# Decay exponents of a chunked state-space scan: from a TensorE matmul to rows of sums and a per-partition bias

## The chip, the cores and the metric

One core of one Trainium2 chip runs the whole kernel in one launch. The metric is the device time of an execution in microseconds (us). The kernel before was run three times: 657.72, 658.55 and 658.92 us, median 658.55. Engines are named as the profile names them: PE is TensorE's matmul and PEld its weight load, ACT is ScalarE, DVE is VectorE, POOL is GpSimd, SP issues the DMAs (SPq in the rows).

## The reference

A block with adaptive layer norm: modulation from a condition, layer norm, a Mamba2 layer, a gated residual, a second layer norm, a linear layer with binarized weights, and a second gated residual. The input is (4, 512, 512). The Mamba2 layer is what matters here (its chunk is 128 tokens; the kernel uses chunks of 64, which gives the same sums):

```
xBCzA = einsum('bld,ed->ble', h, in_proj_w)          # 1024 x, 512 B, 512 C, 1024 z, 64 dt
xBC   = silu(causal_conv4(xBCzA[..., :2048]) + bias)
dt    = softplus(xBCzA[..., 3072:])                  # 64 heads
A     = cumsum(-dt) inside a chunk                   # per head and token
Lm[s, z]  = exp(A[s] - A[z])  for z <= s, else 0     # the decay matrix, per head
Y_diag    = (C[s] . B[z]) * Lm[s, z]  applied to x[z]
Y_off     = exp(A[s]) * C[s] . (state at the chunk's start)
state     = exp(A_end) * state + sum_z exp(A_end - A[z]) B[z] x[z]
out   = ((Y_diag + Y_off + D * x / dt) * silu(z)) @ out_proj_w.T
```

`Lm` is computed for all 64 heads in 8 groups of 8 (the 8 heads of a group share B and C). The change is in how the exponent A[s] - A[z] comes about and how its upper triangle is cut away.

## The kernel before

**Tiling.** The main loop has 16 steps (4 pairs of head groups, `gp`, times 4 batches, `b`), each of 4 units; a unit is 128 tokens, that is two chunks of 64, of two head groups (q = 0, 1). Tokens z of both chunks lie on the 128 partitions, and a row of 512 columns holds 8 heads of 64 tokens s. `for v in range(-2, NU)` runs 66 rounds of four slots; in round v different engines work on units v, v+1 and v+2. Each step also projects six tiles of 128 output columns (x, x, B, C, z, z), 12 matmuls of 512 columns each: three half tiles per round, in slots 1 to 3. Three PSUM banks, `A`, take them in turn: ScalarE's `linear` (L1368), VectorE's `convolve` (three taps, L1472), ScalarE's `tanh`, VectorE's `silu`.

**The order of the work** is written out by hand: every engine runs its own list of instructions in order, and semaphores tie them. In round v, with u = v + 2:

- TensorE, slot 0: `diagonal(v)`, `offdiagonal(v)`, `states(v+1)`, `gram(v+1)`; slot 1: a half projection, `turn_x(u)`; slot 2: `decay(u, 0)`, a half projection; slot 3: `decay(u, 1)`, `turn_b(u)`, a half projection. In part of the rounds two weight pieces are turned as well, after slot 3's projection and after `gram`.
- ScalarE, slot 2: `linear` of a tile that ended in slot 1, `exponent(u, 0)`, `spread(u)` (x to SBUF, from `turn_x`), `tanh`; slot 3: `linear` of a tile that ended in slot 2, `exponent(u, 1)`, `copy_b(u)` (B to SBUF, from `turn_b`), `tanh`. Slots 0 and 1: copies of weight pieces, `linear`, `tanh`.
- VectorE, slot 1: state update, `collect(v)` (output of the unit); slot 2: state update, `mix(v+1, 0)`, `mix(v+1, 1)` (exponentials times gram); then `silu` and `convolve` as they are due.
- GpSimd: `weigh(u)`, `fade` of the states, sums and gates of the finished step. SP: all DMAs; at a step's start the output of the last step and the scales of the next, and in each round `load_decays(v+4)`.

`states(v+1)` (L1260) waits for `bt_read`, which `copy_b(v+1)` (L1397) raises, and for `xw_done`, which `weigh` raises behind `spread`. `copy_b(v+1)` stands in ScalarE's slot 3 of round v-1. By the order of the tiles, in rounds v = 4n+1 and 4n+3 a tile ends in slot 1, so that ScalarE's slot 2 begins with its `linear`; in rounds 4n and 4n+2 one ends in slot 2, with its `linear` at slot 3. A `tanh` stands in slot 2 of rounds 4n, 4n+1 and 4n+2. The tile of round 4n+1 is a gate tile (z), whose `linear` has an immediate scale; the others have a per-partition scale and bias.

**The exponent before** (L1222). One matmul of 84 rows, `Lm` (84x128) times `R` (84x512), writes A[s] - A[z] for one head group to PSUM bank `DB`: rows 0 to 63 hold an identity against a triangle of -16384 (the mask), rows 64 to 79 the high and low part of A[z] against -1, rows 80 to 83 ones against A[s] of the two chunks. The constant rows are built at the start (`constant_shapes`, L396, on GpSimd; the memsets at L491 to L493 on VectorE; four copies at L707 and L708 on ScalarE). Per unit four small DMAs (`load_decays`, L1077) bring the other rows from `a_scratch`, where `store_decays` (L360) has put the high and low parts (`decays`, L638, and `low_sums`, L625). `exponent` (L1384) is one activation of 512 columns from `DB` to `M`; it waits for `d_done` of its matmul.

Of the kernel before, what the change touches and what calls it, by code (L numbers as in the profile page):

```python
# [5 lines left out]
F32 = mybir.dt.float32  # L6
# [19 lines left out]
BIG = 16384.0  # L26
# [11 lines left out]

R_NEG, R_POS, R_ALL = 64, 80, 84
# [41 lines left out]
def adaln_kernel(nc, x, w_in, conv_w, conv_b, z_bias, d_skip, w_out, w_ffn, b_ffn, cond, w_mod, out):  # L81
    with ExitStack() as ctx:
# [27 lines left out]
        s.a_d = nc.dram_tensor("a_scratch", (2, NB * NH, L), F32).ap()  # L110
# [75 lines left out]
def first_part(nc, s, outer, x, w_in, conv_w, conv_b, z_bias, d_skip, cond, w_mod):  # L186
# [7 lines left out]
    chunk_on = kept("chunk_on", [P, L])  # L194
# [6 lines left out]
    with ExitStack() as ctx:  # L201
# [16 lines left out]
    konst, kcopy, zeroed = sem("konst"), sem("kcopy"), sem("zeroed")  # L218
# [13 lines left out]
    A_DT, A_SUM, A_END, A_LO = 7, 8, 9, 10  # L232
    B_HI, B_EA, B_CD, B_WE = 1, 2, 3, 4
# [3 lines left out]
    start.d_scr, start.d_dd, start.h_lo, start.w_pool, start.zeroed, start.kcopy, start.we_ev = (  # L237
        d_scr, d_dd, h_lo, w_pool, zeroed, kcopy, we_ev)
# [120 lines left out]

    def store_decays(sp, pb):  # L360

        rows2 = slice(pb * P, pb * P + P)
        hi, sums, ea = (s.chain[:, pb, i, :] for i in (2, 3, 4))
        sp.wait_ge(a_act[pb], B_HI)
        sp.dma_start(s.a_d[0, rows2, :], hi).then_inc(d_scr[pb], 16)
        sp.wait_ge(a_v[pb], A_LO)
        sp.dma_start(s.a_d[1, rows2, :], sums).then_inc(d_scr[pb], 16)
# [5 lines left out]
        sp.wait_ge(d_scr[pb], 5 * 16)  # L373
# [12 lines left out]
    def gpsimd(pool):  # L386
# [9 lines left out]
        def constant_shapes():  # L396
            mrow = stage[0:64, :].rearrange("p (h s) -> p h s", s=Q)
            pool.wait_ge(gpc_half, 1)
            pool.wait_ge(konst, 3)
            pool.affine_select(out=mrow, in_=mrow, compare_op=ALU.is_ge, fill=-BIG,  # L400
                               base=0, pattern=[[0, 2 * HG], [1, Q]], channel_multiplier=-1).then_inc(konst, 1)

            lrow = lstage[0:64, :].rearrange("p (r z) -> p r z", z=Q)
            pool.wait_ge(konst, 4)
            pool.affine_select(out=lrow, in_=lrow, compare_op=ALU.not_equal, fill=1.0,
                               base=0, pattern=[[0, 4], [-1, Q]], channel_multiplier=1).then_inc(konst, 1)

# [13 lines left out]
            pool.wait_ge(konst, 8)
            pool.affine_select(out=odd, in_=odd, compare_op=ALU.is_ge, fill=0.0,
# [1642 lines left out]
```

## Time and profile before

| | |
|---|---|
| median of three runs | 658.55 us |
| the profiled execution | 658.04 us |
| its span | 656.3 us |
| TensorE busy | 612.0 us, 93% of the span |
| VectorE busy | 504.1 us, 77% |
| ScalarE busy | 383.8 us, 58% |
| GpSimd busy | 355.8 us, 54% |
| chain that ended last | TensorE 78%, VectorE 7%, GpSimd 4%, ScalarE 3%, DMA 3% |
| the 128 decay matmuls in that chain (L1227) | 4% |
| DMA | 70.5 MB, 107 GB/s over the span |

A time of the table is the time in which the engine had at least one instruction in flight. Matmuls are pipelined: the mean of one 512-column matmul is some 400 ns, while the next one starts 230 ns after it. So a price on an engine that is never idle is read from start to start of neighbours, not from the duration. The same holds for ScalarE, whose neighbours overlap a little. The chain of waits says which engine the end hung on at each moment; a stretch where an engine idles costs nothing unless the chain passes there.

### The profile page before, as it was taken

How to read it: one execution, taken by the hardware profiler on the slowest of the kernel's cores; microseconds unless marked ns; L12 is line 12 of the kernel's file. 1: busy time of each engine (PE TensorE's matmuls, PEld its weight loads, DVE VectorE, ACT ScalarE, POOL GpSimd, SP SyncE). 2: the span in 40 equal slices, each digit the busy share in tenths (PEclk: the TensorE clock that was granted, in tenths of full speed). 3: DMA queues.
4: the chain of work that ended last, by engine and by line, in shares of the span. 5: the costliest groups of instructions: out<-in, count | busy, mean ns of one | idle time of the engine just before them, and what ended most of it. 6: DMA issues, size and time to landing. Idle time of an engine off the chain costs nothing.

```text
span 656.3 us, 21241 instructions
## 1 busy us (share of the span) xinstructions
PE 612.0 (93%) x8345; PEld 481.2 (73%) x8345; DVE 504.1 (77%) x928; ACT 383.8 (58%) x844; POOL 355.8 (54%) x411
## 2 busy tenths in 40 slices
PE   2788899999999999999999999999997999999995
PEld 1565677787787777878777787787875777888884
DVE  6797799978778787787977778778695566787756
ACT  2788555456465455655545655656664437566565
POOL 4776114347537355554543755547574657766642
PEclk9799999999999999999999999999999999999999
DMA  8734120613221221421222253231325735444411
GB/s 296 224 131 163 39 67 29 203 66 103 67 92 60 83 72 54 148 74 41 70 76 100 88 152 102 70 120 64 97 71 166 224 106 147 137 129 128 129 49 64
DMA packets 59866, 70.52 MB, mean 107 GB/s; under 512 B 13972, under 2 KB 33460, under 8 KB 59256
## 3 DMA queue, kind: packets, MB, share of 16 engines
q1 hardware_dynamic: 59768, 69.17, 33.0%
q8 instruction: 67, 1.10, 0.7%
q14 instruction: 31, 0.25, 0.1%
HBM read 54.45 MB, written 14.70 MB: 105 GB/s over the span
## 4 chain that ended last, share of the span: by engine, by line
PE 78%; DVE 7%; POOL 4%; issue 4%; ACT 3%; DMA 3%; SPq 1%; POOLq 0%; DVEq 0%; ACTq 0%
PE bank L1218 37%; PE bank L1985 12%; PE pair L1283 7%; PE bank L1227 4%; PE bank L2018 4%; PE pair L1256 3%; PE bank L1313 2%; PE bank L1236 2%; PE pair L1269 2%; DVE m_cv L1472 1%; POOL h_lo L435 1%; PE pair L1296 1%; DMA h_lo_place<-y_scratch 1%; PE bank L1245 1%; DVE p_xn L514 1%
## 5 line engine op out<-in xcount | busy, mean ns | idle before, releaser
L1472 DVE SCALAR_TENSOR_TENSOR m_cv<-bank,gpc,m_cv 128x511 f32<-128x511 f32 (+2 forms) x192 | 143.5, 748 | 36.0 <-ACT m_cv L1375 31.5
L1218 PE MATMUL bank<-h_hi,w_hi 128*128 128x512 f32 x384 | 163.2, 425 | 1.6 <-POOL h_lo L435 1.5
L1218 PE MATMUL bank<-h_hi,w_lo 128*128 128x512 f32 x384 | 152.0, 396 | 0.0
L1218 PE MATMUL bank<-h_lo,w_hi 128*128 128x512 f32 x384 | 151.4, 394 | 0.0
L1387 ACT ACTIVATE m_M<-bank 128x512 f32<-128x512 f32 x128 | 76.1, 594 | 65.9 <-PE bank L1227 64.1
L1375 ACT ACTIVATE m_cv<-bank,gpc 128x512 f32<-128x512 f32 x96 | 72.0, 750 | 72.6 <-PE bank L1218 72.1
L1614 POOL TENSOR_TENSOR m_S<-m_S,m_cd 128x128 f32<-128x128 f32 x96 | 40.2, 419 | 126.5 <-DVE m_S L1535 65.4
L1218 PEld LDWEIGHTS bank<-h_hi,w_hi 128*128 128x128 f32 x384 | 73.1, 190 | 22.1 <-issue 3.1
L1604 POOL TENSOR_TENSOR m_Xw<-m_Xp,wend 128x256 f32<-128x256 f32 x64 | 39.8, 622 | 85.4 <-ACT m_Xp L1395 85.4
L1218 PEld LDWEIGHTS bank<-h_hi,w_lo 128*128 128x128 f32 x384 | 72.5, 189 | 16.7
L1502 DVE TENSOR_TENSOR m_M<-m_M,pair 128x512 f32<-128x512 f32 x128 | 81.8, 680 | 0.3 <-issue 0.3
L1218 PEld LDWEIGHTS bank<-h_lo,w_hi 128*128 128x128 f32 x384 | 73.1, 190 | 11.6
L1283 PEld LDWEIGHTS pair<-m_M,m_Xp 64*32 64x32 f32 x4096 | 45.4, 105 | 21.4 <-issue 21.3
L1839 POOL TENSOR_TENSOR t_y_lo<-h_lo_place,t_y_hi 128x1024 fp32r<-128x1024 f32 x16 | 39.1, 2441 | 38.8 <-ACT t_y_hi L1785 34.3
L1382 ACT ACTIVATE bank<-m_cv 128x512 f32<-128x512 f32 x96 | 58.4, 608 | 2.6 <-DVE m_cv L1472 2.6
L1283 PE MATMUL pair<-m_M,m_Xp 64*32 64x64 f32 x4096 | 55.8, 224 | 3.7 <-DVE m_M L1502 3.7
L1227 PE MATMUL bank<-R,Lm 84*128 84x512 f32 x128 | 56.7, 443 | 2.6 <-ACT m_M L1387 2.5
L1985 PE MATMUL bank<-h_hi,t_y_hi 128*128 128x512 f32 x128 | 51.5, 403 | 1.3 <-POOL t_y_lo L1839 1.3
L1985 PE MATMUL bank<-h_hi,t_y_lo 128*128 128x512 f32 x128 | 50.7, 396 | 0.0
L1985 PE MATMUL bank<-h_lo,t_y_hi 128*128 128x512 f32 x128 | 50.7, 396 | 0.0
L1493 DVE SCALAR_TENSOR_TENSOR m_gate<-bank,m_cv 128x512 f32<-128x512 f32 x32 | 22.1, 690 | 34.4 <-ACT bank L1382 34.4
L1625 POOL TENSOR_TENSOR m_t<-m_xs,m_dd 128x512 f32<-128x512 f32 x32 | 40.6, 1292 | 6.7 <-DMA m_dd<-dd_scratch 5.5
(179 smaller groups left out, 1228.9 us busy)
## 6 DMA issues: line engine op xcount, KB each, us to landing
m_ea<-ea_scratch SPq DMA_DIRECT2D x32, 256.0 KB
m_dd<-dd_scratch SPq DMA_DIRECT2D x32, 256.0 KB
y_scratch<-m_t SPq DMA_DIRECT2D x16, 512.0 KB, 3.4
h_lo_place<-y_scratch SPq DMA_DIRECT2D x16, 512.0 KB, 4.5
p_wm<-in_L_wmod_dram SPq DMA_DIRECT2D x6, 1024.0 KB, 6.7
m_wraw<-in_L_attn_in_proj_w_dram SPq DMA_DIRECT2D x18, 256.0 KB, 3.4
w_lo_place<-in_L_attn_input__dram SPq DMA_DIRECT2D x16, 256.0 KB, 4.8
out_dram<-t_o SPq DMA_DIRECT2D x16, 256.0 KB, 2.3
```

The lines of the kernel that those rows point to most:

```text
L1218: ins = pe.matmul(A[k % 3][:, :], w[:, t, kc, :], h[:, n % NB, kc, :], start=(m == 0), stop=(m == 11))
L1227: pe.matmul(DB[:, :], s.Lm[:, u % 2, q, :], s.R[:, u % 2, q, :], start=True, stop=True).then_inc(d_done, 1)
L1283: ins = pe.matmul(YS[32 * j:32 * j + 32, c, q * Q:(q + 1) * Q], Xp[half, u % 2, HG * q + h, :], M[half, u % 2, q, h * Q:(h + 1) * Q], star ...
L1375: act.activation(cv[:, k % 3, :], A[k % 3][:, :], ACT.Identity, scale=scale, bias=bias).then_inc(lin_done, 1)
L1382: act.activation(A[k % 3][:, :], cv[:, k % 3, :], ACT.Tanh).then_inc(tanh_done, 1)
L1387: act.activation(M[:, u % 2, q, :], DB[:, :], ACT.Exp).then_inc(exp_done, 1)
L1472: ins = dve.scalar_tensor_tensor(out=cv[:, k % 3, lag:], in0=A[k % 3][:, 0:L - lag], scalar=s.gpc[:, gp, o:o + 1], in1=cv[:, k % 3, lag:], ...
L1502: dve.tensor_tensor(m, m, g, ALU.mult).then_inc(m_done, 1)
L1604: pool.tensor_tensor(Xw[:, :, :].rearrange("p q (j e d) -> p (q j) e d", e=2, d=HD), src, w, ALU.mult).then_inc(xw_done, 1)
L1614: pool.tensor_tensor(S1[:, c, :].rearrange("p (h d) -> p h d", h=HG), S[:, (m - 1) % 4, :].rearrange("p (h d) -> p h d", h=HG), cd[:, b // ...
L1625: pool.tensor_tensor(t1[:, q, :], xs[:, n % 2, q, :], dd[:, q, :], ALU.mult).then_inc(t1_done, 1)
L1985: ins = pe.matmul(OB[i][:, :], y[:, i, k, :], w[k], start=(k == 0 and m == 0), stop=(k == KI - 1 and m == 2))
```

## The change

- The two decay matmuls per unit, their operands `Lm` and `R`, the constants in them and the semaphore `d_done` are gone. PSUM bank `DB` is no longer used in the loop.
- `load_decays` now brings the row of sums A[s] of a chunk, 1024 numbers for two head groups, to all 64 partitions of the chunk: two DMAs of 64 x 4 KB per unit into `s.T`. Its buffer is free at `exp_done` instead of `d_done`.
- `store_sums` writes these rows, by eight DMAs per block of two batches, as soon as the sums are there; `store_decays` comes after the first loads and is shorter.
- -A[z] is the bias: `less_turn` turns the sums (four TensorE transposes per block, into `DB`), `less_copy_first` (VectorE) and `less_copy_second` (ScalarE) negate them into `s.less`.
- `exponents(u, q)` is eight activations of 128x64, SBUF to SBUF, each with the bias of its head; `spread(u)` now comes before `exponents(u, 0)`.
- The mask is now a product: VectorE's new `mask(v+1)` multiplies gram by a triangle of ones in PSUM, before the state update of slot 2. The exponentials above the diagonal can be large, so `mix` takes the minimum with 1 first (one instruction as before).
- At the start the constants of the old matmul are not built any more; `chunk_on`, which the scan of the sums reads, has moved into two free rows of `chain`.

```
-            def decay(u, q):
-                if q == 0:
-                    pe.wait_ge(rl_ready[u % 2], 64 * (u // 2 + 1))
-                wait(pe, exp_done, 2 * u + q)
-                pe.matmul(DB[:, :], s.Lm[:, u % 2, q, :], s.R[:, u % 2, q, :], start=True, stop=True).then_inc(d_done, 1)
...
-            def exponent(u, q):
-                act.wait_ge(d_done, 2 * u + q + 1)
+            def exponents(u, q):
+                gp, b, i = u // (NB * UPS), u // UPS % NB, u % UPS
+                act.wait_ge(rl_ready[u % 2], 32 * (u // 2 + 1))
+                act.wait_ge(start.le_ev, UPS if b < 2 and gp == 0 else 2 * UPS)
                 wait(act, yd_done, u - 1)
-                act.activation(M[:, u % 2, q, :], DB[:, :], ACT.Exp).then_inc(exp_done, 1)
+                for h in range(HG):
+                    cols = slice(h * Q, h * Q + Q)
+                    less = s.less[:, gp, b, i, HG * q + h:HG * q + h + 1]
+                    ins = act.activation(M[:, u % 2, q, cols], s.T[:, u % 2, q, cols], ACT.Exp, bias=less)
+                ins.then_inc(exp_done, 1)
...
                     if sl == 2 and u < NU:
-                        exponent(u, 0)
                         spread(u)
+                        exponents(u, 0)
                     if sl == 3 and u < NU:
-                        exponent(u, 1)
+                        exponents(u, 1)
                         copy_b(u)
...
                 for c in range(2):
-                    first = R_POS + 2 * c
-                    sp.dma_start(s.R[first:first + 2, u % 2, :, :].bitcast(F32).rearrange("r q (h s) -> r (q h) s", s=Q),
-                                 a_v[:, b, gp, :, chunk(u, c)]).then_inc(rl_ready[u % 2], 16)
-                for r in range(2):
-                    first = R_NEG + HG * r
-                    sp.dma_start(s.Lm[first:first + HG, u % 2, :, :].bitcast(F32),
-                                 na_v[r, b, gp, :, :, tok(u)]).then_inc(rl_ready[u % 2], 16)
+                    row = a_v[b, gp, 2 * (u % UPS) + c:2 * (u % UPS) + c + 1, :]
+                    sp.dma_start(s.T[Q * c:Q * c + Q, u % 2, :, :].rearrange("p q n -> p (q n)"),
+                                 row.broadcast_to([Q, 2 * HG * Q])).then_inc(rl_ready[u % 2], 16)
...
-                    sp.wait_ge(d_done, 2 * (v + 2) + 2)
+                    sp.wait_ge(exp_done, 2 * (v + 2) + 2)
                     load_decays(v + 4)
...
+            def mask(u):
+                dve.wait_ge(g_done, u + 1)
+                if u == 0:
+                    dve.wait_ge(start.konst, 6)
+                g = YS[:, :, 384:384 + Q]
+                dve.tensor_tensor(g, g, s.tri[:, :].unsqueeze(1).broadcast_to([P, 2, Q]), ALU.mult).then_inc(mask_done, 1)
...
-                dve.tensor_tensor(m, m, g, ALU.mult).then_inc(m_done, 1)
+                dve.scalar_tensor_tensor(out=m, in0=m, scalar=1.0, in1=g, op0=ALU.min, op1=ALU.mult).then_inc(m_done, 1)
...
+    def store_sums(sp, pb):
+        sp.wait_ge(a_v[pb], A_SUM)
+        for n in range(2 * GP):
+            rows = slice(2 * HG * n, 2 * HG * n + 2 * HG)
+            sp.dma_start(s.a_d[2 * GP * pb + n].rearrange("c (m s) -> m c s", s=Q),
+                         s.chain[rows, pb, 3, :].rearrange("m (c s) -> m c s", s=Q)).then_inc(d_scr[pb], 16)
+        sp.wait_ge(d_scr[pb], 2 * GP * 16)
...
+    def less_turn(pe, pb):
+        pe.wait_ge(a_v[pb], A_SUM)
+        if pb == 0:
+            pe.wait_ge(h_act, 9)
+        for i in range(UPS):
+            ins = pe.transpose(s.DB[:, i * P:(i + 1) * P], s.chain[:, pb, 3, i * P:(i + 1) * P], s.ident[:, :])
+        ins.then_inc(le_pe, 1)
```

## Rows read from the trace of the kernel before

**Rows 1.** Busy time by stretch: us, busy us (instructions) of each engine, granted clock, DMA.
```profile
85.20:488.30 403.10, 397.61 (x6824) 315.59 (x6825) 326.66 (x623) 233.77 (x522) 209.58 (x279) 1.00 0.28 87
26.00:30.00 4.00, 2.76 (x9) 2.07 (x9) 2.98 (x8) 3.55 (x8) 3.92 (x6) 0.50 1.01 347
```

**Rows 2.** Waits: engine, line, what for; us in total, times, longest.
```profile
PE pair L1269 <- ACT m_BTs L1400: 1.2, 1, 1.2
```

**Rows 3.** Timeline around one hand-over: start, duration in us, instruction, idle before.
```profile
93.78 0.28 ACT L1400 ACTIVATE m_BTs<-bank 128x128 f32<-128x128 f32 x1
...
94.20 0.45 PE L1269 MATMUL pair<-m_Xw,m_BTs 64*64 64x128 f32 x8 [1.16 <-ACT m_BTs L1400]
```

**Rows 4.** Timeline of TensorE, from three units.
```profile
302.69 0.40 PE L1269 MATMUL pair<-m_Xw,m_BTs 64*64 64x128 f32 x8
303.33 0.48 PE L1218 MATMUL bank<-h_hi,w_hi 128*128 128x512 f32 x1
...
306.69 0.39 PE L1227 MATMUL bank<-R,Lm 84*128 84x512 f32 x1
306.92 0.27 PE L1245 MATMUL bank<-ident,m_Bt 128*128 128x128 f32 x1
...
316.81 0.40 PE L1269 MATMUL pair<-m_Xw,m_BTs 64*64 64x128 f32 x8
317.25 0.50 PE L1218 MATMUL bank<-h_hi,w_hi 128*128 128x512 f32 x1
...
318.52 0.39 PE L1218 MATMUL bank<-h_hi,w_lo 128*128 128x512 f32 x1
318.75 0.38 PE L1236 MATMUL bank<-ident,m_xs 128*128 128x128 f32 x2
```

**Rows 5.** Timeline of ScalarE: neighbouring instructions.
```profile
55.17 0.20 ACT L644 ACTIVATE p_cde<-chain 128x8 f32<-128x8 f32 x1
55.27 0.62 ACT L645 ACTIVATE chain<-chain 128x512 f32<-128x512 f32 x1
...
77.84 1.32 ACT L671 ACTIVATE chain<-chain,p_root 128x512 f32<-128x512 f32 x2
...
299.76 0.69 ACT L1375 ACTIVATE m_cv<-bank,gpc 128x512 f32<-128x512 f32 x1
300.35 0.59 ACT L1387 ACTIVATE m_M<-bank 128x512 f32<-128x512 f32 x1
300.83 0.28 ACT L1400 ACTIVATE m_BTs<-bank 128x128 f32<-128x128 f32 x1
...
649.57 0.47 ACT L1801 ACTIVATE t_hf<-bank,mod_t 128x128 f32<-128x128 f32 x1
649.91 0.48 ACT L1801 ACTIVATE t_h_hi<-bank,mod_t 128x128 fp32r<-128x128 f32 x1
```

**Rows 6.** Groups by line and form: count, busy us, mean ns, idle before.
```profile
L1502 DVE TENSOR_TENSOR m_M<-m_M,pair 128x512 f32<-128x512 f32 x128 | 81.8, 680 | 0.3 <-issue 0.3
...
L1382 ACT ACTIVATE bank<-m_cv 128x512 f32<-128x512 f32 x96 | 58.4, 608 | 2.6 <-DVE m_cv L1472 2.6
...
L1472 DVE SCALAR_TENSOR_TENSOR m_cv<-bank,gpc,m_cv 128x511 f32<-128x511 f32 x64 | 47.8, 746 | 31.5 <-ACT m_cv L1375 31.5
...
L1535 DVE TENSOR_TENSOR m_S<-m_S,pair 128x128 f32<-128x128 f32 x96 | 26.7, 279 | 9.6 <-PE pair L1296 8.7 <-POOL m_S L1614 0.9
...
L1395 ACT ACTIVATE m_Xp<-bank 128x256 f32<-128x256 f32 x64 | 24.4, 381 | 0.0
...
L671 ACT ACTIVATE chain<-chain,p_root 128x512 f32<-128x512 f32 x10 | 6.9, 716 | 2.3 <-DVE chain L602 2.1
```

**Rows 7.** The chain of waits around 211 us: start, us, what.
```profile
211.41 4.76 DMA Lm<-a_scratch
```

**Rows 8.** Timeline at 78 us (TensorE) and 505 us (ScalarE).
```profile
77.98 0.45 PE L1269 MATMUL pair<-m_Xw,m_BTs 64*64 64x128 f32 x8 [1.88 <-ACT p_grow L756]
...
505.27 1.06 ACT L1785 ACTIVATE t_y_hi<-h_lo_place 128x1024 fp32r<-128x1024 f32 x1 [4.12 <-DMA h_lo_place<-y_scratch]
```

More of the change, by code:

```diff
@@ L25 @@
 KS = 4
-BIG = 16384.0
 DT_MAX = 87.0
@@ L472, in gpsimd @@
         pool.wait_ge(a_v[0], A_DT)
-        for n in range(8, 16):
+        for n in range(8, 12):
             low_part(n)
+        for n in range(12, 16):
+            low_part(n)
+        chunk_starts(1)
         pool.wait_ge(t_pe, 16)
@@ L557, in vector @@
         sums(dve, 0)
-        normalize(12)
-        low_sums(dve, 0)
-        for i in range(13, 16):
+        for i in range(12, 16):
             normalize(i)
+        less_copy_first(dve)
         convolve(0)
@@ L623, in sums, with less_of, less_copy_first, less_copy_second @@
                           ALU.subtract).then_inc(a_v[pb], 1)
-    def low_sums(dve, pb):
-        hi, pl = s.chain[:, pb, 2, :], s.chain[:, pb, 3, :]
-        dve.wait_ge(a_act[pb], B_CD)
-        dve.tensor_tensor(pl, pl, hi, ALU.subtract).then_inc(a_v[pb], 1)
+    def less_of(pb, i):
+        return (s.less[:, :, 2 * pb:2 * pb + 2, i, :],
+                s.DB[:, i * P:(i + 1) * P].rearrange("p (q g h) -> p g q h", q=2, g=GP))
+    def less_copy_first(dve):
+        dve.wait_ge(le_pe, 1)
+        for i in range(UPS):
+            dst, src = less_of(0, i)
+            dve.tensor_scalar(dst, src, -1.0, None, ALU.mult).then_inc(le_ev, 1)
+    def less_copy_second(act):
+        act.wait_ge(le_pe, 2)
+        for i in range(UPS):
+            dst, src = less_of(1, i)
+            act.activation(dst, src, ACT.Copy, scale=-1.0).then_inc(le_ev, 1)
     def skips(dve, pb):
@@ L915, in first_part @@
     start.sync, start.tensor, start.scalar, start.vector, start.gpsimd = sync, tensor, scalar, vector, gpsimd
[L916 to L917 removed]
+    start.store_decays, start.store_skips, start.store_gates, start.store_sums = store_decays, store_skips, store_gates, store_sums
+    start.less_turn, start.less_copy = less_turn, less_copy_second
+    start.factors, start.finish_times, start.sums, start.skips, start.squares = factors, finish_times, sums, skips, squares
     start.decays, start.end_copy, start.end_turn = decays, end_copy, end_turn
@@ L1157, in sync @@
                 if v == 3:
+                    start.store_sums(sp, 1)
                     start.store_decays(sp, 1)
@@ L1361, in tensor @@
                         start.end_turn(pe, 1)
+                        start.less_turn(pe, 1)
                     if slot in TAIL_AT:
```

131 lines of the change are left out of this document (50 added, 81 removed).

## The prediction

> **What bounds the kernel now.** I read three views, in this order. First the busy time by stretch: from 85.2 to 488.3 us, which is units v = 0 to 57 of the main loop, TensorE is busy 397.6 of 403.1 us while VectorE has 326.7 and ScalarE 233.8 [rows 1]. The reader is to see that TensorE has no gap and ScalarE has 42% of its time free. That invites the sum "take work from the full engine, give it to the free one". The second view, the timeline of one unit, says what order the work has on each engine; the third, the starts of neighbouring ScalarE instructions, says what one instruction really occupies. The argument rests on the last two, because the loop has a ring in it that the shares don't show.
>
> The ring, in the code: in loop step v TensorE does states(v+1), gram(v+1), half a projection, turn_x(v+2). `states(v+1)` waits for bt_read, the end of `copy_b(v+1)`, which ScalarE does last in slot 3 of step v-1. ScalarE's slot 2 of step v needs that turn_x (spread), and in two of four steps also the projection just before it (linear). Only behind these come both exponentials and the next copy_b. So: copy_b, states, gram, half a projection, turn_x, spread, exponentials, copy_b. One turn is one unit. Today the ring is slack: states waited for copy_b once, 1.2 us [rows 2]; in that place copy_b ended at 93.78 + 0.28 = 94.06 and the first states matmul started at 94.20, so the hand-over costs 0.14 [rows 3].
>
> **What TensorE loses.** A decay matmul holds the array from 306.69 to 306.92, 0.23 us [rows 4]; 128 of them are 29 us, 0.46 per unit. Units 0 to 57 take 403.1/58 = 6.95 us each [rows 1], so TensorE alone would need 6.5.
>
> **What an exponential costs ScalarE.** The 512-column one starts 0.48 before its successor (300.35 to 300.83) [rows 5]. The new one is 64 columns, SBUF to SBUF, with a per-partition bias, a form that the trace doesn't show. What it shows, start to start [rows 5]:
> - two squares of 512 columns, SBUF to SBUF, with a bias of this kind: together 1.32, one of them 0.716 [rows 6], so 0.60 apart;
> - 8 columns, SBUF, without it: 55.17 to 55.27, 0.10 apart;
> - 128 columns with scale and bias per partition: 649.57 to 649.91, 0.34 apart.
> A column costs 0.83 ns (0.59 at 512 [rows 5] against 0.381 at 256 [rows 6]). The squares leave 0.60 - 0.43 = 0.18 us fixed, the third row 0.34 - 0.11 = 0.23 for two operands, the second 0.09 for none: about equal steps. So 0.177 + 0.053 = 0.230 us each. Bounds: 0.15 if the operand were free (second row), 0.34 if nothing overlapped (0.716 - 0.37). I take 0.236, because three shapes lie on one line and the squares are the nearest form, with 0.006 on top for the wait and the signal that each eight carry (0.05 together): 1.89 for eight, 3.78 for a unit against 0.96 now.
>
> The Trainium skill, "ScalarE: Activation LUTs", section "What ACT_TABLE_LOAD costs", speaks against this change: an activation with a pointer bias takes about 280 ns plus 0.833 ns per column, and neighbours overlap by about 93 ns. That would be 240 ns each, 3.84 us per unit; no 64-column row exists here to confirm it, and by it the forecast would be some 4 us later.
>
> **The turn of the ring, worked out.** From the timeline of a unit without weight pieces [rows 4]: states starts at 316.81, turn_x ends at 318.75 + 0.38 = 319.13, the projection ends at 318.52 + 0.39 = 318.91. With 0.14 for the hand-over and 0.03 for the wake-up, spread starts 2.49 after copy_b's end and a linear 2.27 after it. Pitches on ScalarE: spread 0.27 and tanh 0.52 (0.381 and 0.608 less the overlap of 0.1 that neighbours show) [rows 6], linear 0.59 for gate tiles (299.76 to 300.35), which have one pointer operand, and 0.68 for the others, which have two, copy_b to its end 0.28 [rows 5]. By the written order of slots 2 and 3:
> - v = 4n and 4n+2: 2.49 + spread 0.27 + 1.89 + tanh 0.52 + linear 0.68 + 1.89 + 0.28 = 8.02
> - v = 4n+1: 2.27 + linear 0.59 + 0.27 + 1.89 + tanh 0.52 + 1.89 + 0.28 = 7.71
> - v = 4n+3: 2.27 + 0.68 + 0.27 + 1.89 + 1.89 + 0.28 = 7.28
> Four units 31.0, 7.76 per unit, over TensorE's own 6.5: the ring closes. The same sum with two wide exponentials and the decays (8.02 - 2 x 1.41 + 0.5) gives 5.7, under 6.95, as the one wait says. The other tanh, linear and weight copies fall in ScalarE's gap of 2.3 us after copy_b and stay covered. A weight piece that TensorE turns behind gram puts 0.20 into the ring (states to projection 302.69 to 303.33, against 316.81 to 317.25) [rows 4]; 25 of them by v = 57.
> Units 0 to 57: 14 x 31.03 + 8.02 + 7.71 = 450.2, + 5.0 = 455.2, + 0.5 for the second block's decays in v = 2, against 403.1 now: **+52.6**.
>
> **Other parts.**
> - VectorE: the mask of 128x128 from PSUM, per unit, isn't in the trace: 0 below, if it only fills a gap; I take 0.28, the nearest row (state update, 279 ns); 0.75, a 512-column tap, above. The mixes as a two-step operation: between today's 0.68 and the taps' 0.75, taken at 0.68 [rows 6]. VectorE has 5.6 of 6.95 per unit now [rows 1], so 5.9 of 7.76. In v = 4n, where it is latest, it has from the ring's start: linear's end 0.8, three taps 2.2, collect and updates 1.3, silu 0.6, mask 0.25, mixes 1.3, in all 6.4; diagonal and offdiagonal (1.1) then bring states to 7.5, before copy_b at 8.0. So it costs nothing; at the upper ends (0.6 more) 0.1 in every fourth unit.
> - Sums to 64 partitions: two DMAs of 256 KB per unit in place of four small ones, two issues fewer. Queued behind y and the scales, a small load landed 4.76 us after its issue [rows 7]. 512 KB more makes about 2 us more; from the issue to the first use there are some 7 us at a step's start. Between 0 and 2 us for each of three group changes, nothing elsewhere: + 1. SP now waits for exp_done in place of d_done, some 2 us later in the round; behind it in SP's queue are the loads of skips and weights, whose buffers aren't read for a unit or more, and the sums themselves, needed nearly two units later: nothing, and 0 to 2 us for each of the 16 steps if that margin failed (rival 3).
> - Start: the constants on POOL and VectorE and ScalarE's four staging copies go; store_sums (8 DMAs), less_turn and its copies come, in gaps. The first states matmul at 77.98 waited 1.88 for ScalarE [rows 8]: it gains about 1 from the earlier constants and 0.7 from the decay matmul's wait. The next unit gains 1 more: **-2.7**, between -4 and +2.
> - End: at v = 60 ScalarE waited 4.12 for y until 505.27 [rows 8]. The load is issued behind exp_done of unit 60 and a 512 KB load now: + 2.5; the exponentials of v = 60 and 61 are uncovered by 0.5 each: **+3.5**. The tail after them is unchanged.
>
> Sum: 52.6 + 1 - 2.7 + 3.5 = +54.4 on the profiled run's own 658.04 (span 656.3 and 1.7 around it); that run lies 0.5 under the median of 658.55. Forecast: 712.
>
> **Rivals.**
> 1. Faster: the free 42% takes the work, TensorE stays full and gives back its 29 us: 658.0 - 29.4 - 2.7 = 626. For it: the busy shares. Against it: it decides when the turn is under 6.5, which needs 1.26 less in 16 exponentials, a pitch under 0.157, next to the lower bound. 6%.
> 2. Little change: the ring doesn't bind (ScalarE gets spread or copy_b through earlier than the written order lets it), and only its total counts: 233.8/58 = 4.03 per unit - 0.96 + 3.78 = 6.85 against 6.95: 658 - 6 + 1 = 653. The waits in order speak against it. 5%.
> 3. Data for the exponentials come late at each step's start: y, scales and sums are 1.5 MB together, and ScalarE stands in front of everything. At 2 to 3 us for each of 15 steps: 712 + 38 = 750. For it: the 4.76 [rows 7]. Against: longer units give the load more time. 8%.
> 4. The array's clock falls. TensorE would idle 1.3 us per unit. The granted clock was 0.50, 1.2 GHz, in 26 to 30 us, where TensorE was busy 69% [rows 1]; at half speed the ring's 2.3 become 4.3. If a fifth of the units had it: 12 x 2 = + 24, 736. In the loop it stood at 1.00 with TensorE 99% busy [rows 1], which says little of 84%. 4%.
> That the change doesn't do what it says has no room: the exponentials read the DMA's rows, no matmul remains.
>
> **How the numbers follow.** The ring has 77%. Its own range is 0.01 us of pitch for about 10 us: 696 to 728 with the bounds of start, end and DMA. To hold 8 in 10 the range 692 to 730 takes the ring and a part of rivals 3 and 4. A difference of 0.2% (1.3 us) is what can be told from none: faster 0.09 (rival 1 and 3 of the 5% of rival 2), same 0.01 and slower 0.01 from the rest of rival 2, and slower otherwise; rounded 0.09, 0.02, 0.89.
>
> **What would show it.** Right: starts of exponentials 0.23 to 0.24 apart; TensorE waiting for copy_b before states in nearly every unit, over 50 us in all; units of 7.3 to 8.0 with the shortest at v = 4n+3; ScalarE busy about 550 us; TensorE's share near 84%. Wrong: a pitch outside 0.22 to 0.25; units of one length; ScalarE's waits ending on a DMA rather than on turn_x and the projection; VectorE ending TensorE's waits; clock under 0.95 in the loop.

## The result: 12% slower, and 28 us beyond the forecast

| | before | after |
|---|---|---|
| median of 4 runs, side by side | 658.13 us (657.03 to 658.92) | 739.82 us (736.60 to 740.31) |
| ratio, 95% interval | 1 | 1.1244 (1.1213 to 1.1276) |
| profiled execution; its span | 658.04; 656.3 | 736.60; 734.9 |

The forecast was 712, range 692 to 730: the direction is right, the size is not. The terms are compared below in the profiled execution, where +78.6 us of span stand against a sum of +54.4. Ratios here are taken from executions that nothing disturbed, which in e6 and e7 leaves out the longer ones of their medians.

The page after: busy us, share of the span, instructions; the costliest group of ScalarE; the start of the chain of waits.

```profile
PE 609.5 (83%) x8225; PEld 472.0 (64%) x8225; DVE 520.2 (71%) x991; ACT 550.1 (75%) x1738; POOL 352.6 (48%) x410
...
PE 41%; ACT 35%; issue 9%; DVE 6%; DMA 5%; POOL 3%; SPq 1%; ACTq 0%; POOLq 0%; DVEq 0%
...
L1388 ACT ACTIVATE m_M<-sums,less 128x64 f32<-128x64 f32 x1024 | 255.8, 339 | 5.2 <-DMA sums<-a_scratch 5.2
```

The stretch of units v = 0 to 57, which answers to [rows 1]: us, then busy us (instructions) of PE, PEld, DVE, ACT and POOL, granted clock, DMA share, GB/s; and 4 us inside one of its units.

```profile
84.50:560.90 476.40, 393.98 (x6718) 306.11 (x6718) 342.16 (x684) 387.11 (x1337) 211.95 (x282) 0.98 0.50 134
...
240.00:244.00 4.00, 4.00 (x14) 3.08 (x13) 3.77 (x9) 1.43 (x7) 0.62 (x1) 0.59 0.50 136
```

From the first `states` matmul of v = 0 to that of v = 58 the loop took 403.4 us before (86.18 to 489.54, nearly the stretch of [rows 1]) and takes 476.4: that is 73.0 of the 78.6 us. TensorE has 394.0 busy and 82.4 idle us in it; before it had 397.6 and 5.5 [rows 1]. The waits name the place: `states` waited for copy_b once before [rows 2], and in 58 of 64 units now.

```profile
PEld pair L1266 <- issue: 62.4, 59, 7.2
...
ACT m_cv L1370 <- PE bank L1222: 49.6, 33, 4.1
PE pair L1266 <- ACT m_BTs L1402: 48.9, 58, 2.7
...
ACT m_Xp L1397 <- PE bank L1233: 34.4, 31, 2.6
...
PE pair L1280 <- DVE m_M L1513: 14.2, 15, 2.1
PE bank L1222 <- DVE m_xs L1496: 13.0, 15, 1.5
```

One turn of the ring, in the timelines of ScalarE and TensorE: start, duration in us, instruction, idle before it. It answers to [rows 3] and [rows 4].

```profile
322.78 0.38 ACT L1397 ACTIVATE m_Xp<-bank 128x256 f32<-128x256 f32 x1 [1.40 <-PE bank L1233]
323.06 2.01 ACT L1388 ACTIVATE m_M<-sums,less 128x64 f32<-128x64 f32 x8
324.98 0.58 ACT L1377 ACTIVATE bank<-m_cv 128x512 f32<-128x512 f32 x1
325.50 0.77 ACT L1370 ACTIVATE m_cv<-bank,gpc 128x512 f32<-128x512 f32 x1
326.16 2.01 ACT L1388 ACTIVATE m_M<-sums,less 128x64 f32<-128x64 f32 x8
328.07 0.26 ACT L1402 ACTIVATE m_BTs<-bank 128x128 f32<-128x128 f32 x1
330.66 0.69 ACT L1370 ACTIVATE m_cv<-bank,gpc 128x512 f32<-128x512 f32 x1 [2.33 <-PE bank L1222]
```
```profile
328.48 0.45 PE L1266 MATMUL pair<-m_Xw,m_BTs 64*64 64x128 f32 x8 [0.61 <-ACT m_BTs L1402]
...
328.97 0.50 PE L1222 MATMUL bank<-h_hi,w_hi 128*128 128x512 f32 x1
...
330.46 0.38 PE L1233 MATMUL bank<-ident,m_xs 128*128 128x128 f32 x2
```

The reader is to see the order that the prediction wrote down, with nothing between its steps: turn_x, spread, eight exponentials, tanh, linear, eight exponentials, copy_b, and 0.14 us behind its end the states matmuls. Eight exponentials take 1.92 us from start to next start (323.06 to 324.98), 0.240 each; 1.89 had been forecast. From one first states matmul to the next it is 8.1, 7.8, 8.0 and 7.5 us in most groups of four units, where 8.02, 7.71, 8.02 and 7.28 had been worked out.

Two units don't fit: v = 6 took 13.9 us and v = 7 took 9.0. ScalarE, SyncE's queue, and GpSimd with the first `states` matmul of v = 7 at that place:

```profile
138.54 0.38 ACT L1397 ACTIVATE m_Xp<-bank 128x256 f32<-128x256 f32 x1 [1.91 <-PE bank L1233]
144.16 2.02 ACT L1388 ACTIVATE m_M<-sums,less 128x64 f32<-128x64 f32 x8 [5.24 <-DMA sums<-a_scratch]
...
149.08 0.26 ACT L1402 ACTIVATE m_BTs<-bank 128x128 f32<-128x128 f32 x1
```
```profile
120.65 3.92 SPq L364 DMA_DIRECT2D a_scratch<-chain  x8
125.94 0.34 SPq L373 DMA_DIRECT2D ea_scratch<-chain  x1
126.32 1.12 SPq L376 DMA_DIRECT2D cd_scratch<-p_cde  x2
...
132.95 0.43 SPq L1128 DMA_DIRECT2D y_scratch<-m_t  x1
133.43 1.69 SPq L1095 DMA_DIRECT2D m_ea<-ea_scratch  x2
135.16 1.33 SPq L1089 DMA_DIRECT2D sums<-a_scratch  x2
136.54 1.25 SPq L1101 DMA_DIRECT2D m_dd<-dd_scratch  x2
```
```profile
146.94 2.49 POOL L1633 TENSOR_TENSOR m_t<-m_xs,m_dd 128x512 f32<-128x512 f32 x2 [12.72 <-DMA m_dd<-dd_scratch]
149.38 0.63 POOL L1612 TENSOR_TENSOR m_Xw<-m_Xp,wend 128x256 f32<-128x256 f32 x1
...
150.11 0.70 PE L1266 MATMUL pair<-m_Xw,m_BTs 64*64 64x128 f32 x8 [7.05 <-POOL m_Xw L1612]
```

The load of sums that the exponentials need at 138.9 was issued at 135.16, behind 15 us of stores and other loads, and landed at 144.16. The load issued behind it, of the skip factors (m_dd, 136.54), came later still: GpSimd waited 12.72 us for it, its `weigh` (m_Xw) stands behind that product, and this is what TensorE waited for last. ScalarE's copy_b, held up by the sums, was only 0.7 us earlier (149.34 against 150.01). So two late loads stand side by side, and to take away one shows the other.

### The profile page after: what moved, and what is told of

It is laid out like the page before. It is cut to its first block, busy times and chain, and to the rows that moved or that the text cites. A ratio compares the mean times of both kernels' runs of the same rounds, so it can differ in the third digit from the quotient of the medians.

```text
span 734.9 us, 21778 instructions
## 1 busy us (share of the span) xinstructions
PE 609.5 (83%) x8225; PEld 472.0 (64%) x8225; DVE 520.2 (71%) x991; ACT 550.1 (75%) x1738; POOL 352.6 (48%) x410
## 4 chain that ended last, share of the span: by engine, by line
PE 41%; ACT 35%; issue 9%; DVE 6%; DMA 5%; POOL 3%; SPq 1%; ACTq 0%; POOLq 0%; DVEq 0%
ACT m_M L1388 25%; PE bank L1222 17%; PE bank L1993 10%; PE bank L2024 3%; PE pair L1266 3%; ACT m_cv L1370 3%; ACT bank L1377 2%; DVE m_cv L1475 2%; PE bank L1310 2%; DMA p_wa_raw<-in_L_attn_in_proj_w_dram 1%; DMA m_dd<-dd_scratch 1%; PE bank L1233 1%; ACT m_BTs L1402 1%; DMA h_lo_place<-y_scratch 1%; ACT m_Xp L1397 1%
## 5 line engine op out<-in xcount | busy, mean ns | idle before, releaser
L1388 ACT ACTIVATE m_M<-sums,less 128x64 f32<-128x64 f32 x1024 | 255.8, 339 | 5.2 <-DMA sums<-a_scratch 5.2
L1222 PE MATMUL bank<-h_hi,w_hi 128*128 128x512 f32 x384 | 172.9, 450 | 14.5 <-DVE m_xs L1496 13.0
L1222 PE MATMUL bank<-h_hi,w_lo 128*128 128x512 f32 x384 | 155.6, 405 | 0.0
L1222 PE MATMUL bank<-h_lo,w_hi 128*128 128x512 f32 x384 | 155.1, 404 | 0.0
L1370 ACT ACTIVATE m_cv<-bank,gpc 128x512 f32<-128x512 f32 x96 | 71.4, 743 | 49.6 <-PE bank L1222 49.6
L1222 PEld LDWEIGHTS bank<-h_hi,w_hi 128*128 128x128 f32 x384 | 75.1, 196 | 37.5 <-DVE m_xs L1496 9.0
L1222 PEld LDWEIGHTS bank<-h_hi,w_lo 128*128 128x128 f32 x384 | 74.8, 195 | 17.6
L1513 DVE SCALAR_TENSOR_TENSOR m_M<-m_M,pair 128x512 f32<-128x512 f32 x128 | 82.2, 684 | 2.1 <-ACT m_M L1388 0.5
L1222 PEld LDWEIGHTS bank<-h_lo,w_hi 128*128 128x128 f32 x384 | 75.6, 197 | 9.4
L1266 PE MATMUL pair<-m_Xw,m_BTs 64*64 64x128 f32 x448 | 29.2, 297 | 59.0 <-ACT m_BTs L1402 48.9
L1280 PE MATMUL pair<-m_M,m_Xp 64*32 64x64 f32 x4096 | 55.4, 225 | 15.2 <-DVE m_M L1513 14.2
L1266 PEld LDWEIGHTS pair<-m_Xw,m_BTs 64*64 64x64 f32 x448 | 15.2, 134 | 65.9 <-issue 62.4
```

The lines of the kernel that those rows point to most:

```text
L1222: ins = pe.matmul(A[k % 3][:, :], w[:, t, kc, :], h[:, n % NB, kc, :], start=(m == 0), stop=(m == 11))
L1266: ins = pe.matmul(YS[group, c, 256:384], BTs[half, group], Xw[half, q, :], start=True, stop=True)
L1280: ins = pe.matmul(YS[32 * j:32 * j + 32, c, q * Q:(q + 1) * Q], Xp[half, u % 2, HG * q + h, :], M[half, u % 2, q, h * Q:(h + 1) * Q], star ...
L1370: act.activation(cv[:, k % 3, :], A[k % 3][:, :], ACT.Identity, scale=scale, bias=bias).then_inc(lin_done, 1)
L1388: ins = act.activation(M[:, u % 2, q, cols], s.T[:, u % 2, q, cols], ACT.Exp, bias=less)
L1513: dve.scalar_tensor_tensor(out=m, in0=m, scalar=1.0, in1=g, op0=ALU.min, op1=ALU.mult).then_inc(m_done, 1)
```

## The experiments

Each time is the median of its runs beside runs of the kernel before on the same chip (655.9 to 656.6 us in the four sets of runs); "ratio" is to that kernel, with its 95% interval. The kernel after was timed beside a kernel before of 658.1 us, so a difference of medians from its 739.8 is some 2 us too large, and where a few us matter the ratios are the ones to compare, with 1.1244 (1.1213 to 1.1276).

### Is it the small exponentials? Two kernels that have only one side

e4_split_before: the kernel before, decay matmuls and all, with its wide exponential cut in eight.
```
-  act.activation(M[:, u % 2, q, :], DB[:, :], ACT.Exp)
+  for h in range(HG):
+      act.activation(M[:, u % 2, q, cols(h)], DB[:, cols(h)], ACT.Exp, bias=half)
```


> The kernel before with its decay matmuls, and ScalarE's exponential of 512 columns split into eight of 64 with a per-partition bias (a constant -0.5, so all decays are scaled by exp(-0.5)). Ring theory: from PSUM one costs 0.20, a group 1.6 instead of 0.48; the turn becomes 5.7 + 2.2 = 7.9 us: 658 + 58 x 0.9 + 5 = 705 to 725, with TensorE waiting for copy_b in most units. Rival, ScalarE's idle 42% takes it (total 4.0 + 2.2 = 6.3 per unit): 656 to 665.

Measured: 713.93, ratio 1.0892 (1.0840 to 1.0943). The time is as expected: cutting the exponentials alone costs 57 us in a kernel that has nothing else of the change. The wait that the expectation named is not the one that shows:

```profile
PE bank L1228 <- ACT m_M L1390: 38.6, 64, 2.1
...
PE pair L1270 <- ACT m_BTs L1404: 4.9, 11, 2.0
```

In every unit TensorE waits for the bank `DB`, which the second decay matmul may write only when the first group's exponentials have read it; for copy_b it waits in 11 units. That ring doesn't exist in the kernel after. So e4 shows what small exponentials cost a kernel whose TensorE is full, and not the ring through copy_b.

e3_wide_exp: the kernel after with one 512-column exponential per head group (the own sum of the group's first head serves all eight).
```
-  for h in range(HG): ... activation(M[.., cols], T[.., cols], Exp, bias=less(h))
+  activation(M[:, u % 2, q, :], T[:, u % 2, q, :], Exp, bias=less(0))
```


> The changed kernel with one activation of 512 columns per head group instead of eight of 64; it takes the own sum of the first head for all eight, so seven heads in eight get a wrong decay. Everything else of the change stays (loads, mask, VectorE's two-step mixes). Ring theory: the turn is 5.5 us, TensorE is full again and gives back its 29 us, less the late load in unit 6 (0 to 8 us): 625 to 642. Rival, the loads of 512 KB per unit or the mask slow the loop: above 658.

Measured: 663.75, ratio 1.0110 (1.0075 to 1.0146). The hoped 29 us aren't there even with wide exponentials; the rest of the change eats them. Two kernels look for the eater.

e7_no_triangle: e3_wide_exp without VectorE's `mask(u)`, so that the upper triangle isn't cut off.
```
 if sl == 2 and 0 <= v + 1 < NU:
-    mask(v + 1)
     update(v + 1, 1)
```


> The kernel with one 512-column exponential per head group (own sum of one head only) and, beside it, without VectorE's multiplication of the two head groups' gram by the triangle (64 instructions of 0.29 us, 18.5 us). If VectorE is what keeps that kernel from the 29 us that TensorE lost in work: 650 to 658, TensorE's waits for m_M gone. Rival, what holds it back is the stall at the seventh unit and the larger loads: 661 to 666.

Measured: 669.43, ratio 1.0107 (1.0070 to 1.0143), against 1.0110 with the mask (the ratios are the ones to compare). The rival: 64 mask instructions of 0.29 us cost nothing that shows.

e9_few_rows: e3_wide_exp with small loads (the tile keeps old sums from the third unit on).
```
+  some = 2 * HG * Q if u < 2 else 64
   sp.dma_start(T[...][:, 0:some], row[:, 0:some].broadcast_to([Q, some]))
```


> The kernel with one 512-column exponential per head group, whose loads of sums bring 64 columns instead of 1,024 from the third unit on (the rest of the tile keeps old values): same count of transfers, 31 MB less. Theory: the rows arrive early enough as it is and cost little beside other transfers, 658 to 664. Rival, the transfers are what eats the gain: 640 to 652.

Measured: 647.72, ratio 0.9852 (0.9798 to 0.9905). The rival: 16 us lie in 30.5 MB. ScalarE's wait for the sums in e3, with whole rows, and TensorE's waits for VectorE in e9, which were 7.8 and 6.1 us in e3:

```profile
ACT m_M L1386 <- DMA sums<-a_scratch: 20.0, 12, 3.8
```
```profile
PE pair L1281 <- DVE m_M L1512: 7.9, 6, 2.2
...
PE bank L1223 <- DVE m_xs L1495: 6.1, 9, 2.6
```

In e9 no wait of ScalarE for the sums is left, and v = 6 takes 8.6 us in place of 14.2. It is also the only kernel here that is faster than before. It isn't a version to use, but it says what the removed matmuls are worth when no sums are late: 9 of 29 us.

### Is the ring through copy_b the ring? The order on ScalarE

e1_copy_first:
```
 if sl == 3 and u < NU:
-    exponents(u, 1)
     copy_b(u)
+    exponents(u, 1)
```


> The changed kernel with one swap: ScalarE does copy_b(u) before exponents(u, 1) in slot 3. Ring theory: copy_b, states, gram, half projection, turn_x, spread, exponents(u, 0), copy_b then holds only one group of eight, 8.0 - 1.9 = 6.1 us, and binds no more; TensorE (6.5 per unit and weight pieces) or ScalarE's own total sets the pace, 6.6 to 6.9 per unit against 7.95. Time 655 to 685 us, and TensorE's wait for copy_b under 10 us instead of 49. Rival, ScalarE's total alone or late DMAs set the changed kernel's pace: the order inside slot 3 doesn't matter, 730 to 742.

Measured: 734.66, ratio 1.1195 (1.1152 to 1.1237), an interval that overlaps with that of the kernel after. The wait that the prediction had called the bound is gone, and the time with it is not. The waits:

```profile
PE pair L1280 <- DVE m_M L1513: 27.2, 13, 2.9
...
PE bank L1222 <- DVE m_xs L1496: 21.4, 15, 2.7
...
PE pair L1266 <- ACT m_BTs L1402: 0.8, 2, 0.5
```

The chain of waits shows what came in its place (start us, us, what):

```profile
315.55 0.82 ACT m_M L1388 x3
316.37 0.68 ACT m_cv L1370
317.04 0.03 issue
317.07 0.76 DVE m_cv L1475
...
317.85 0.76 DVE m_cv L1475
...
320.23 0.68 DVE m_xs L1496
320.91 0.04 issue
320.95 1.63 PE bank L1222 x6
```

Now the `linear` of the next slot stands behind the eight exponentials, behind it the three taps and the silu on VectorE, and behind the silu the projection that needs its bank. Units go 8.8, 6.2, 8.8, 6.2: a pair takes 15.0 us where it took 15.5 to 15.9.

Something else took a part of the gain: the granted clock over units 0 to 57, 0.98 in the kernel after.

```profile
82.70:556.70 474.00, 394.12 (x6724) 308.57 (x6725) 342.31 (x683) 386.52 (x1334) 211.18 (x282) 0.94 0.49 134
```

From v = 8 on there are fifteen pairs of units that ran at the full clock in both kernels: 15.2 us each here, 16.0 in the kernel after. At that rate (an estimate) 29 pairs would have gained 24 us; the loop gained 2.4. From v = 8 on twelve units here ran partly at 1.2 GHz, three in the kernel after. So the ring through `linear` and the clock both stand behind the missing gain, and no run separates them. In e5 below the clock is 0.93.

e5_exps_last and e6_tanh_first: the tanh of a slot also ahead of the exponentials, with copy_b ahead (e5) or still behind them (e6).
```
 if sl == 2: spread(u)
+if sl == 3: copy_b(u)          # e5; in e6 it stays last
 for k in due(slot, TANH_LAG): tanh(k)
+if sl >= 2: exponents(u, sl - 2)
```


> The changed kernel with the order on ScalarE changed in two places: copy_b(u) and the tanh of a slot stand ahead of the slot's eight exponentials. Theory of two rings: in the kernel with copy_b alone ahead, the chain of waits runs linear, three convolution steps, tanh, silu, free bank, projection, with the eight exponentials (2.01 us) between the projection's end and the tanh; that ring is as long as the ring through copy_b, which is why taking the exponentials out of one gave 5 us of 50. With both relieved the time is 680 to 712 and TensorE's share of the span is over 85%. Rival, a third limit (ScalarE busy 550 us in whatever order, or the squares of rows that come late): 725 to 736.

> The changed kernel with the tanh of a slot ahead of its exponentials, copy_b(u) still behind them. Theory of two rings: the ring through copy_b still has its 8 exponentials and sets the pace alone, 730 to 740. Rival, the ring through tanh was the one that counted: 690 to 715, as with both moved.

Measured: 746.65, ratio 1.1368 (1.1344 to 1.1392), and 762.92, ratio 1.1526 (1.1436 to 1.1616). Both theories missed: both kernels are slower than the one after. In e5's groups, the idle time ahead of the tanh (the last column) is 36.8 us; in the kernel after it is 1.2.

```profile
L1377 ACT ACTIVATE bank<-m_cv 128x512 f32<-128x512 f32 x96 | 57.3, 597 | 36.8 <-DVE m_cv L1475 36.8
```

The tanh has to wait for VectorE's taps anyway; the exponentials had filled that wait, and now stand behind it. In e6 TensorE's wait for copy_b is 71.4 us in 61 units: there the ring through copy_b became longer.

e15_half_wide: slot 3's group as one wide exponential (its first head's own sum for all eight), slot 2's as it was.
```
+if q == 1: activation(M[:, u % 2, q, :], T[:, u % 2, q, :], Exp, bias=less(0)); return
 for h in range(HG): ...
```


> The changed kernel in which the second head group of a unit (slot 3, ahead of copy_b) has one 512-column exponential with the own sum of its first head, and the first group keeps its eight. All wide gives 664, all small 737 to 740. Theory of the ring through copy_b: the turn loses 1.4 us a unit, which takes it under TensorE's own 6.9, and the time is 668 to 682. Rival, both groups cost alike, whatever ring they stand in: 695 to 708.

Measured: 689.36, ratio 1.0485 (1.0428 to 1.0543), between the two ranges, so both theories missed. Half of the small exponentials cost about a third of the whole (26 of 76 us over e3_wide_exp): the cost isn't in proportion to the count.

e10_four_a_slot: blocks of four over four slots, tanh behind them, copy_b ahead. (The expectation also names sums stored at v = 2; the kernel that ran stores them at v = 3, like the kernel after.)
```
 if sl == 2: spread(u)
+if sl == 3: copy_b(u)
+if sl >= 2: exponents(u, 0, part=sl - 2)           # heads 0..3, 4..7
+if sl <  2: exponents(u - 1, 1, part=sl)
 for k in due(slot, TANH_LAG): tanh(k)
```


> The changed kernel with the 16 exponentials of a unit in four blocks of four, one block in each of four slots (ahead of the slot's tanh, copy_b ahead of them), and the second half's sums stored at v=2. Moving the tanh ahead of the exponentials had cost 12 to 28 us, because the exponentials then no longer filled ScalarE's wait for the convolutions; so the block has to stand there, but may be shorter. Theory, what delays TensorE is the length of a block of eight (1.92 us) in front of a linear, a tanh or a copy: blocks of four take about 1 us from one of the two waits of a unit, 655 + 60 = 715 or less (690 to 718). Rival, what counts is ScalarE's work between its waits, however it is cut: 725 to 735, as with copy_b first and early sums together.

Measured: **683.37**, ratio 1.0388 (1.0344 to 1.0433), below the range that its theory had given: the same 1,024 exponentials for 56 us less. Busy time from 256 to 384 us, first the kernel after, then this one:

```profile
256.00:384.00 128.00, 109.09 (x1843) 84.44 (x1835) 91.23 (x184) 103.24 (x359) 57.43 (x76) 0.97 0.48 129
```
```profile
256.00:384.00 128.00, 119.39 (x2123) 92.70 (x2121) 104.91 (x215) 118.98 (x416) 64.84 (x87) 1.00 0.54 146
```

ScalarE is 93% busy there, TensorE too, and units 7 to 35 run at the pace of the kernel before (1.2 us apart after 28 units). That is near the 6.85 us a unit of rival 2, ScalarE as a mere total; that its total is what bounds this order isn't shown.

e18_blocks_of_eight and e19_copy_behind take e10 apart: blocks of eight at slots 2 and 0; and e10 with copy_b behind its slot's four.
```
+if sl == 2: exponents(u, 0)         # e18
+if sl == 0: exponents(u - 1, 1)

 if sl >= 2: exponents(u, 0, sl - 2) # e19
 if sl == 3: copy_b(u)
```


> The kernel with four exponentials a slot, but in two blocks of eight, at slots 2 and 0 of a unit (in the changed kernel: slots 2 and 3), copy_b ahead. What is open is whether the gain of 51 to 56 us came from shorter blocks or from taking the second block out of slot 3. Theory, block length in front of linear and tanh: 705 to 725. Rival, distance between the blocks: 680 to 690, as with blocks of four.

> The kernel with four exponentials a slot, with copy_b behind its slot's four instead of ahead. Theory of the ring through copy_b: with blocks of four its turn is 8.0 - 1.92 - 0.96, about 5.1 to 6.1 us, under TensorE's 6.9, so nothing changes: 681 to 686. Rival, the copy is still on the way that sets the pace: 690 to 705.

Measured: 694.42, ratio 1.0565 (1.0517 to 1.0613), and 684.82, ratio 1.0424 (1.0392 to 1.0457). e18 differs from e1 in nothing but the second block's slot: moving it out of slot 3 brings 40 us (734.7 to 694.4). Cutting the blocks brings 11 us more (694.4 to 683.4), and where copy_b stands no longer matters.

### SyncE's queue and the bytes

e2_sums_early: `store_sums(1)` at v = 2, a unit ahead of `store_decays(1)`.
```
+if v == 2: start.store_sums(sp, 1)
 if v == 3:
-    start.store_sums(sp, 1)
     start.store_decays(sp, 1)
```


> The changed kernel with store_sums(1) one round earlier (v = 2 instead of 3), so that its eight writes and its wait don't stand ahead of the loads of units 8 and 9 in SP's queue. Theory: the 5.2 us wait of ScalarE for the sums and the clock's fall behind it go, unit 6 takes 8 instead of 13.9 us: 731 to 735 against 740. Rival, the late load comes from traffic and not from the queue's order: within 2 us of 740.

Measured: 734.39, ratio 1.1196 (1.1140 to 1.1251). The time is in the theory's range, though by the ratio the gain is 3 us and not clear of noise. v = 6 takes 10.1 us, not 13.9, and not the 8 that was expected: ScalarE's wait for the sums is down to 0.6 us, but GpSimd still waits 9.3 for the skip factors.

e13_after_few_rows is the kernel after with e9's small loads; e14_few_rows_sums_early has e2's edit as well.
```
+  sp.dma_start(T[...][:, 0:some], row[:, 0:some].broadcast_to([Q, some]))   # e13, e14
+if v == 2: start.store_sums(sp, 1)                                         # e14
```


> The changed kernel whose loads bring 64 of 1,024 columns of sums from the third unit on (same count of transfers, 31 MB less; the tile keeps old values). In the kernel with one wide exponential this gave 16 us: 5.6 at v=6 and 10 over the rest. Theory: here ScalarE sets the pace from v=7 on, so only the stall at v=6 and the units with late rows go: 728 to 735. Rival, the bytes slow every unit also here: 718 to 726.

> The kernel with few rows and the sums of the second half stored at v=2. Theory: the stall at v=6 needed both, the 13 transfers of the stores ahead of the load and the load's bytes; without the bytes, storing earlier gives 0 to 2 us more: 727 to 734. Rival, the two costs add: 5 us less than the kernel with few rows alone.

Measured: 732.17, ratio 1.1142 (1.1083 to 1.1200), and 727.47, ratio 1.1080 (1.1028 to 1.1131). The first is in the theory's range. The second is 4.7 us less, which fits the rival and the end of the theory's range, and is within the scatter of the runs; the times don't decide. The units do: v = 6 and 7 took 13.9 and 9.0 us in the kernel after, 10.2 and 8.5 in e13, 8.0 and 7.4 in e14, the pace of the ring. So bytes and queue each made a part of that stall.

e16_transfers_ahead and e17_transfers_ahead_only: SyncE issues a step's skip factors and the last stage's first loads ahead of its wait for the exponentials, on e10 and on the kernel after.
```
+if v == 2 or (v > 2 and i == 2 and n < LAST): load_skips(v // UPS + 1)
+if v == 58: load_first_tail()
 if v + 4 < NU:
     sp.wait_ge(exp_done, 2 * (v + 2) + 2)
     load_decays(v + 4)
-(both further down before)
```


> The kernel with four exponentials a slot (683.4) and, beside it, SyncE's issues in another order: the skip factors of a step and the first loads of the last stage stand ahead of SyncE's wait for the unit's exponentials. In that kernel two units stand out, 14.7 us at v=6 (GpSimd waits 13.5 for skip factors issued at 135.35, and its next Xw stands behind) and 15.8 at v=61 (ScalarE waits 8.1 for y rows issued at 521.1); in the kernel before they are 8.4 and 9.6. Theory: both are SyncE's queue, 6 us each go, 669 to 675. Rival: the bytes on the DMA engines hold them, 679 to 684.

> The changed kernel with that order of SyncE's issues alone, the exponentials in blocks of eight as they were. Theory: the stall at v=6 and half of that at v=7 go, 730 to 735, like storing the second sums early. Rival, at the pace of this kernel the skip factors are hidden: 737 to 741.

Measured: 677.02, ratio 1.0321 (1.0297 to 1.0346), and 734.75, ratio 1.1212 (1.1178 to 1.1246). The first is a little over its range: v = 6 fell from 14.7 to 12.1 us and the long unit near the end (v = 60 by the count of this text) from 15.8 to 11.4, while the one behind it grew from 6.8 to 9.6. At v = 6 the skip factors are early now, and a load of sums issued at 131.1 us landed 9 us later and is the late one. The second is in its range for another reason than the one given: by the ratio it gained 2 us, not clear of noise, and v = 6 and 7 still take 13.3 and 9.0 us. With the skip factors early, the load of sums is the late one (ScalarE waits 3.75 us for it), and copy_b is what TensorE waits for last:

```profile
151.48 0.70 PE L1268 MATMUL pair<-m_Xw,m_BTs 64*64 64x128 f32 x8 [5.35 <-ACT m_BTs L1404]
```

Its gain in the profile is at v = 60, 9.6 us in place of 11.7. e16 is the best order found; it is still 3.2% slower than the kernel before, and no complete version beat that.

## Why the prediction was right and wrong

| step | predicted | measured in the profiled execution |
|---|---|---|
| pitch of a small exponential | 0.236 (bounds 0.15, 0.34) | 0.240 |
| four units of the ring | 31.03 | 31.4 |
| units 0 to 57 | +52.6, and +1 for the sums' transfers | +73.0 |
| start | -2.7 | -1.7 |
| end | +3.5 | +7.2 |
| span | +54.4 | +78.6 |

- **The price of an instruction was right.** The pitch missed by 0.004 us. The Trainium skill, "ScalarE: Activation LUTs", section "What ACT_TABLE_LOAD costs", gives 280 ns plus 0.833 ns per column and an overlap of about 93 ns between neighbours, an estimate of 240 ns for 64 columns; the trace agrees: 1.92 us for eight.
- **The ring was there, and its turn nearly right.** The longer pitch (0.06 a unit) and up to 0.25 more in v = 4n+3 make most of 4.6 us, which is what is left of the missing 19.4 in the loop when the units named below are taken out. In the kernel as it is, 58 waits for copy_b confirm it.
- **That it was the only one was wrong.** e1_copy_first took its wait away and gave back 5 us (3 by the ratio), of 83 over the kernel before, a part of its gain going to the clock. Its chain of waits shows the ring through `linear`, at full clock 0.8 us shorter in two units. That spread and the weight copies, which stand behind a block of 1.92 us too, have such rings isn't shown. The total came out because the longest of them was the one worked out. The forecast for the kernel didn't suffer from this; an order derived from it would have.
- **"Sums to 64 partitions: +1" and "behind it in SP's queue ...: nothing" is the step that failed.** v = 6 and 7 are 7.4 us over the ring. The prediction had counted the queue's waits and not its work: 12 stores (11 of them in two groups whose landing SyncE waits for) and 6 loads stand between the sums of unit 7 and those of unit 8, which were issued 15.8 us apart (119.41 to 135.16); the kernel before had 11.4 there (112.75 to this line):

```profile
124.11 0.78 SPq L1082 DMA_DIRECT2D R<-a_scratch  x2
```

  "Loads of skips ..., whose buffers aren't read for a unit or more" was wrong as well: GpSimd waited 12.7 us for just these, and 5.5 before. With few rows and early sums that stall is gone and the time falls by 12.3 us in all (739.8 to 727.5; 11 by the ratios), partly at the end, where v = 60 takes 9.6 us in place of 11.7. No single term holds the whole miss: with this one right the sum would still be 17 us of span short. Rival 3 (late data, 750) had this mechanism, but at every step, where it struck hard once.
- **Start inside the loop.** v = 0 takes 11.1 us and v = 1 takes 8.7, 4 us over the ring. The small exponentials aren't the reason at v = 0: with wide ones it takes 10.8 (e3, e9; 3.4 of them at 1.2 GHz). ScalarE waits there for VectorE's factors of the second block, and goes on at the same time after (first line) and before (second), although the unit began 1.7 us earlier:

```profile
91.98 0.72 ACT L670 ACTIVATE chain<-chain,p_root 128x512 f32<-128x512 f32 x1 [2.04 <-DVE chain L589]
```
```profile
92.01 0.72 ACT L671 ACTIVATE chain<-chain,p_root 128x512 f32<-128x512 f32 x1 [1.87 <-DVE chain L602]
```

  So what the start had gained ended in this wait, and behind it the block of eight puts the next `states` 1.4 us later than before (95.58 against 94.20); the prediction had carried it through as -2.7. v = 1 has 3.4 us at 1.2 GHz.
- **The clock**, which the sum left out, stands at 0.98 over the loop. Units 18, 26 and 35 are 1.2, 1.1 and 1.2 us over others of their place in the order, and each has 4 us granted 0.57 to 0.59 of 2.4 GHz, the most of it at 1.2 GHz (the row 240 to 244 above). Rival 4 priced this at 24 us; these three are 3.5, and v = 1 and 7 have such stretches too. That the clock made them longer is read from the rows and was not tested by itself.
- **End:** +7.2 for +3.5. v = 58 and 60 take 10.4 and 11.7 us, where they took 7.0 and 9.6. Two of these come from the transfers (e13, e14 and e17: v = 60 at 9.6). Units 58 to 60 after, and before:

```profile
560.89:589.63 28.74, 21.69 (x327) 16.51 (x331) 11.68 (x27) 20.45 (x74) 12.35 (x14) 0.71 0.66 161
```
```profile
489.50:511.60 22.10, 17.68 (x345) 13.71 (x341) 11.09 (x25) 11.38 (x29) 12.89 (x16) 0.93 0.45 133
```

  The granted clock is 0.71 there, where it was 0.93, and TensorE is busy for 4 us more with fewer matmuls. That the clock is the rest of this miss is likely by these rows and was not tested.
- What is left of the 24.2 us over the sum: 4.6 ring, 7.4 at v = 6 and 7, 3.9 at v = 0 and 1, 3.5 in three units, 3.7 end, 1.0 start make 24.1. The 4.6 is by difference and can't serve as a check. The last 3 us between 736.6 and the median of 739.8 are scatter of the runs.

## What to carry to other kernels

When instructions are made many and small on an engine that works in order, count what stands behind each block, not the engine's free share: here the same exponentials cost 76 us in two blocks of eight in adjacent slots and 20 us (683.4 against 663.8) in four blocks of four. Relieving the one product that the profile names as late can show only the next ring; spread the block instead, and put it in front of the instruction that waits anyway. And a load that grows has to be followed through the queue that issues it, at the one place where that queue is fullest, together with the loads that stand behind it and whoever waits for them.

## What the runs showed that wasn't expected

- Taking 128 matmuls of 0.23 us (29 us) from a TensorE that is 99% busy gave 9 us at best (e9_few_rows); from v = 10 to 57, away from the stalls, 0.31 of the 0.46 us a unit (309.9 for 324.7 us). From 256 to 384 us that kernel's TensorE is busy for 125.9 of 128: and VectorE for 111.3. Which of its waits hold back the other 20 us was not taken apart.
- 30.5 MB more, at 155 GB/s and a DMA share of 0.61 from 256 to 384 us, made e3 16 us longer than e9 (92 GB/s, 0.30), 5.6 of them in one unit.
- A 512-column exponential from SBUF with a pointer bias took 0.718 us on average (e3), the one from PSUM without it 0.594 (the kernel before).
